# Rotary exchange by DMA instead of a DVE shuffle, in a macaron block on eight cores

## Chip, cores, metric

One Trainium2 chip, all 8 cores, one launch. The batch of 16 sequences is split: each core takes two whole sequences of 256 tokens and has its own copy of the weights, so the cores exchange nothing. The metric is the device time in microseconds of the slowest core. Engines: PE (TensorE), DVE (VectorE), ACT (ScalarE), POOL (GpSimd), and SP (SyncE), whose queue issues every DMA of this kernel.

## Reference

All in float32. `x` is 16 x 256 x 128. Three sublayers follow each other; the first and the last are the same feed-forward layer with the same weights:

```python
x = x + 0.5 * ffn(layernorm(x))
x = x + retention(layernorm(x))
x = x + 0.5 * ffn(layernorm(x))
```

`ffn` is itself an attention with a mixture of experts behind it:

```python
xn = rmsnorm(x, gamma1)
q, k, v = (xn @ w + b for w, b in ...)                # 16 heads of 64
q, k = rope(q), rope(k)                               # pairs of neighbours (2i, 2i+1) are rotated
attn = softmax(causal(q @ k.T / 8))
attn_out = (attn @ v) @ o_w + o_b + xn
an = rmsnorm(attn_out, gamma2)
gates = top3(softmax(an @ router_w + router_b))       # 31 experts
routed = sum_e gates_e * (gelu(an @ re_w1[e] + re_b1[e]) @ re_w2[e] + re_b2[e])
return shared_mlp(an) + routed + an + attn_out
```

The rotation is `x1 * cos - x2 * sin` and `x1 * sin + x2 * cos` for the two members of a pair.

## The kernel before, in words

**Layers.** The code calls them FFN0, RET and FFN1. Each has a projection and attention part; FFN0 and FFN1 then run 64 expert items (32 for each of the core's two sequences). Every engine has its program written out by hand in one block, and engines meet at semaphores only. Products with weights are made in three passes (high part, low part, low part of the activations), so every weight has to be split into a high and a low part once, in FFN0.

**Units.** The attention of FFN0 and FFN1 goes over 16 units; a unit is one pair of heads of one sequence. Its q and k stand transposed in one PSUM bank: 128 partitions (2 heads x 64) by 512 columns (256 of q, 256 of k). The two members of a rotary pair lie on neighbouring partitions 2i and 2i+1. All q and k projections of units 3 and later go through one bank, `proj_ps`.

**The order of a unit `u` in its engines' loops** (each engine runs its own `attention(layer)`):
- PE (L1032): `masks(u)` (waits for the exponentials of unit u-2), `turned(u-3)` (transposes the normalised probabilities, L1003), `context(u-4)`, `scores(u)` (L989, waits for the rotated q and k), then `pair(u+3)`, the projection of a later unit, which waits until the bank of unit u+2 has been read.
- DVE (L1462): reciprocal of the sums of unit u-1, row maxima of unit u (L1471, L1472), `rotate(u+3)` (L1430), and in FFN0 the low part of one piece of weights (L1369).
- ACT (L760): copies the transposed probabilities of unit u-3 and the context of unit u-4 out of PSUM, for some units adds the bias to q and k of unit u+3 (`biased`, L705), in FFN0 makes the high part of one piece of weights, then the four exponentials of unit u.
- POOL (L581): normalises the probabilities of unit u-1 (L590, four instructions), adds the two halves of the rotation of unit u+3 (`rotated`, L549), and in FFN0 at every fourth unit makes the low part of a piece of weights (L534).

So a unit's q and k are rotated three units before they are used (`QKS = 3`, three buffers `qk_tile`). The table `made_beside` (L130) says which unit is made beside which; the last one, unit 15, is made beside unit 13.

**The rotation before.** DVE writes `swapped`, the tile with neighbouring partitions exchanged, with a shuffle; multiplies the tile by a cosine table and `swapped` by a sine table that carries the sign; POOL adds the two. For units in `BY_ACT` (L65) and for units 0 to 2, ACT has first put the biased q and k into SBUF, and DVE works there. For the others DVE reads PSUM: the shuffle, then two products (one for q, one for k, each 256 columns with the bias as a scalar) from PSUM with the cosine (L1446), then two products of the SBUF tile `swapped` with the sine (L1451).

**SP's queue before.** At L499 SP goes through `STREAM`, 16 pieces of expert weights (256 KB, two of 192). Each is loaded into one of six raw buffers, and a piece waits until the piece that had its buffer has been split. Before piece 8 stand the constants `late` (L474): `ow`, `decay`, `rcos`, `rsin`, `rwo`, together 2.3 MB:

```python
if c == C_PIECES - 2:
    for m in late:
        sp.dma_start(W[m][:, :], ins[m]).then_inc(s_late, 16)
before = [k for k in range(c) if SLOT_OF[k] == SLOT_OF[c]]
if before:
    sp.wait_ge(*low_at(STREAM[before[-1]]))
```

Pieces 3, 7, 11 and 15 are split by POOL, the others by DVE. Buffers repeat like this: piece 6 after piece 0, 7 after 1, 8 after 2, 9 after 3, 10 after 4, 11 after 5, 12 after 10, 13 after 11, and so on. ACT needs piece u-1 in its loop u.

Of the kernel before, what the change touches and what calls it, by code (L numbers as in the profile page):

```python
# [36 lines left out]
HP = HEADS // 2  # L37
# [24 lines left out]
NH = 16  # L62
PAIRS = 14
QKS = 3
BY_ACT = {FFN0: (3, 4, 6, 8, 10), FFN1: tuple(range(4, UNITS, 2))}  # L65


class Signal:
# [46 lines left out]
SLOTS = C_SLOTS + 2  # L115
# [69 lines left out]
def build(nc, x_in, ins, out):  # L185
    ctx = ExitStack()
    with ctx:
# [56 lines left out]
        e_tile = [E_[:, k * T:(k + 1) * T] for k in range(8)]  # L244
        two = lambda ap: ap.rearrange("p (c s) -> p c s", c=2)

        qk_tile, swap_tile = e_tile[0:QKS], e_tile[QKS:QKS + 2]

        rqk_tile = e_tile
        rswap_tile = e_tile[RET_EARLY:2 * RET_EARLY] + [G[:, (u % 2) * T:(u % 2 + 1) * T] for u in range(RET_EARLY, RUNITS)]  # L250
# [66 lines left out]

        def by_act(layer, u):

            return layer != RET and (u < QKS or u in BY_ACT[layer])  # L320

        side_bank = lambda n: (proj_ps, ctx_ps)[n % 2][:, :]
        h_ps = lambda e: (four[0], four[1], pt_ps[1])[e % 3][:, 0:SEQ]
# [38 lines left out]

        v_acc, v_out = signal("v_acc", 2 * TT, 2 * TT), signal("v_out", 2 * TT, 2 * TT)
        qk_acc = signal("qk_acc", UNITS, RUNITS)
        reads = lambda layer, by: sum(by_act(layer, u) == by for u in range(RUNITS if layer == RET else UNITS))
        qk_read_act = Signal(sem("qk_read_act"), [reads(layer, True) for layer in range(3)])
        qk_read_dve = Signal(sem("qk_read_dve"), [reads(layer, False) for layer in range(3)])
        qk_swap, qk_mul, qk_rot = signal("qk_swap", UNITS, RUNITS), signal("qk_mul", UNITS, RUNITS), signal("qk_rot", UNITS, RUNITS)
        s_acc = signal("s_acc", UNITS, RUNITS)
        mx, p_exp, p_inv, p_norm = signal("mx", UNITS), signal("p_exp", UNITS), signal("p_inv", UNITS), signal("p_norm", UNITS)  # L370
        pt, pt_out = signal("pt", UNITS), signal("pt_out", UNITS)
# [106 lines left out]
        @block.sync  # L478
        def _(sp):

            sp.dma_start(xin[:, slots_of[0], :], x_v[:, slots_of[0], :]).then_inc(s_xin[0], 16)
            sp.dma_start(pos, ins["pos"]).then_inc(s_first, 16)
            sp.dma_start(W["cols"][:, :], ins["cols"]).then_inc(s_first, 16)
            sp.dma_start(raw["wq"][:, 0:FIRST_COLS], ins["wq"][:, 0:FIRST_COLS]).then_inc(s_weight["wq"], 16)
            sp.dma_start(W["identf"][:, :], ins["identf"]).then_inc(s_identf, 16)
            sp.dma_start(raw["wk"][:, 0:FIRST_COLS], ins["wk"][:, 0:FIRST_COLS]).then_inc(s_weight["wk"], 16)
            sp.dma_start(to_pairs, ins["to_pairs"]).then_inc(s_spread, 16)
            sp.dma_start(xin[:, slots_of[1], :], x_v[:, slots_of[1], :]).then_inc(s_xin[1], 16)
            sp.dma_start(raw["wv"][:, 0:PIECE], ins["wv"][:, 0:PIECE]).then_inc(s_weight["wv"], 16)
            sp.dma_start(mask_in, ins["maskneg"]).then_inc(s_mask, 16)  # L490
            sp.dma_start(raw["wv"][:, PIECE:FEAT], ins["wv"][:, PIECE:FEAT]).then_inc(s_weight["wv_rest"], 16)
            sp.dma_start(raw["wq"][:, FIRST_COLS:FEAT], ins["wq"][:, FIRST_COLS:FEAT]).then_inc(s_weight["wq_rest"], 16)
            sp.dma_start(raw["wk"][:, FIRST_COLS:FEAT], ins["wk"][:, FIRST_COLS:FEAT]).then_inc(s_weight["wk_rest"], 16)
            for dst, n in small_consts:
                sp.dma_start(dst, ins[n]).then_inc(s_small, 16)
            for n, _, _ in SMALL_WEIGHTS:
                sp.dma_start(raw[n], ins[n]).then_inc(s_weight["small"], 16)

            for c, (n, a, b) in enumerate(STREAM):  # L499
                if c == C_PIECES - 2:  # L500
                    for m in late:
                        sp.dma_start(W[m][:, :], ins[m]).then_inc(s_late, 16)
                before = [k for k in range(c) if SLOT_OF[k] == SLOT_OF[c]]
                if before:
                    sp.wait_ge(*low_at(STREAM[before[-1]]))
                sp.dma_start(raw_of(STREAM[c]), like_raw(STREAM[c], ins[n][:, a:b])).then_inc(s_stream[SLOT_OF[c]], 16)

            sp.wait_ge(s_acc.sem, s_acc.at(FFN0, UNITS))
            sp.wait_ge(*low_at(STREAM[[c for c in range(len(STREAM)) if SLOT_OF[c] == C_SLOTS][-1]]))
            for n, a, b in RETAINING:  # L510
                sp.dma_start(raw_of((n, a, b)), ins[n][:, a:b]).then_inc(s_weight["ret"], 16)
            for g in range(CB):
                sp.wait_ge(x_new.sem, x_new.at(FFN1, g + 1))
                sp.dma_start(out_v[:, slots_of[g], :], xout[:, slots_of[g], :]).then_inc(s_out, 16)
            sp.wait_ge(s_out, 16 * CB)

        @block.gpsimd
        def _(pool):
# [829 lines left out]
        def _(dve):  # L1348
# [26 lines left out]
            def table(tb):  # L1375
                return tb[:, :].unsqueeze(1).broadcast_to((P, 2, SEQ))
# [53 lines left out]
            def rotate(layer, u):  # L1430

                tile, swapped = qk_tile[u % QKS], swap_tile[u % 2]
                if u >= 2:
                    dve.wait_ge(qk_rot.sem, qk_rot.at(layer, u - 1))
                if layer == RET:
                    for i in range(3):
                        rotate_step(u, i)
                    return
                if not by_act(layer, u):

                    hp = unit(u)[1]
                    ps, tile, swapped = two(qk_ps(layer, u)), two(tile), two(swapped)
                    dve.wait_ge(qk_acc.sem, qk_acc.at(layer, u + 1))
                    dve.stream_shuffle(swap_tile[u % 2], qk_ps(layer, u), swap).then_inc(qk_swap.sem, 1)
                    for c, bias in enumerate((qbh[:, hp:hp + 1], col("kb", hp))):
                        last = dve.scalar_tensor_tensor(out=tile[:, c, :], in0=ps[:, c, :], scalar=bias, in1=cosT[:, :],  # L1446
                                                        op0=ALU.add, op1=ALU.mult)
                    last.then_inc(qk_read_dve.sem, 1)
                    dve.wait_ge(qk_swap.sem, qk_swap.at(layer, u + 1))
                    for c, bias in enumerate((qbh[:, HP + hp:HP + hp + 1], col("kbs", hp))):  # L1450
                        last = dve.scalar_tensor_tensor(out=swapped[:, c, :], in0=swapped[:, c, :], scalar=bias, in1=sinT[:, :],  # L1451
                                                        op0=ALU.add, op1=ALU.mult)
                    last.then_inc(qk_mul.sem, 1)
                else:
                    dve.wait_ge(*qk_read(layer, u))
                    dve.stream_shuffle(swapped, tile, swap).then_inc(qk_swap.sem, 1)
                    dve.wait_ge(qk_swap.sem, qk_swap.at(layer, u + 1))
                    dve.tensor_tensor(two(tile), two(tile), table(cosT), ALU.mult)
                    dve.tensor_tensor(two(swapped), two(swapped), table(sinT), ALU.mult).then_inc(qk_mul.sem, 1)  # L1459


# [329 lines left out]
```

## Time and profile before

| what | value |
| --- | --- |
| median of 3 runs | 361.13 us (360.56 to 361.31) |
| profiled execution, its own time | 361.4 us |
| its span on the slowest core | 359.4 us |
| spans of the 8 cores | 357.5 to 359.4 us |
| mean granted TensorE clock of the cores | 0.979 to 0.988 |
| attention of FFN0 (scores of unit 0 to the last output product) | about 18 to 98 us |
| retention, and experts of FFN0 before it | about 98 to 215 us |
| attention of FFN1 | about 221 to 295 us |
| experts of FFN1 | about 295 to 358 us |
| DMA bytes moved on a core | 11.37 MB |

The span is the time from the first to the last instruction on the core; the time of the run has 2.0 us more around it. "Idle before" in a row is the time in which the engine had nothing to run, with the instruction that ended it. A granted clock of 1.00 is the full 2.4 GHz, 0.50 is 1.2 GHz. A landing time runs from the issue of a DMA to its last byte.

### The profile page before, as it was taken

To read this page: it belongs to the slowest core of one execution; us is meant where nothing else is said; L and a number is where in the kernel's file an instruction comes from. 1 tells how busy PE (TensorE), PEld (TensorE's weight loads), DVE (VectorE), ACT (ScalarE), POOL (GpSimd) and SP (SyncE) were. 2 spreads that over 40 slices of the span, in tenths; PEclk is the share of its full clock that TensorE was granted. 3 is DMA by queue.
4 is the path that set the end of the run, shared out by engine and by line. 5 is a ranking of instruction groups with operands and counts; after the bars stand their busy time and mean duration, and the time that the engine had idled before them with its cause. 6 is when DMAs were issued, how large, how long until landed. Compare 5 with 4: busy or idle time off the path is not lost.

```text
span 359.4 us, 7733 instructions; the slowest of 8 cores (357.5 to 359.4 us)
## 1 busy us (share of the span) xinstructions
PE 328.2 (91%) x2656; PEld 283.9 (79%) x2656; DVE 282.9 (79%) x771; ACT 265.8 (74%) x738; POOL 222.7 (62%) x318
## 2 busy tenths in 40 slices
PE   8767989799899999999998988999999999899995
PEld 8546767688788898987887887677878787899994
DVE  3898989958467999997699559699985547697885
ACT  3767988869678998673476576598995877888882
POOL 2346899999616776563257654479999633355442
PEclk9989899999999999999999999699999999999999
DMA  6920661012600000000000000000000000000000
GB/s 145 229 88 20 185 207 31 0 32 83 177 0 0 3 3 0 2 2 1 2 2 0 3 0 0 2 1 2 2 1 3 2 0 2 0 4 3 15 2 15
DMA packets 8918, 11.37 MB, mean 32 GB/s; under 512 B 1456, under 2 KB 6448, under 8 KB 8752
## 3 DMA queue, kind: packets, MB, share of 16 engines
q1 hardware_dynamic: 8880, 10.88, 11.1%
q8 instruction: 21, 0.34, 0.4%
q14 instruction: 17, 0.14, 0.1%
HBM read 10.62 MB, written 0.26 MB: 30 GB/s over the span
## 4 chain that ended last, share of the span: by engine, by line
PE 43%; DVE 21%; ACT 13%; POOL 12%; issue 6%; DMA 2%; SPq 1%; POOLq 0%; DVEq 0%; ACTq 0%
POOL G L590 6%; PE scores L928 6%; PE bank L928 5%; PE transposes L1137 4%; PE transposes L928 4%; PE bank L959 4%; POOL E L549 4%; PE bank L1137 3%; PE scores L989 3%; PE scores L1128 3%; DVE V L1567 3%; PE transposes L1003 3%; DVE gated L1571 2%; PE bank L1016 2%; ACT V L796 2%
## 5 line engine op out<-in xcount | busy, mean ns | idle before, releaser
L590 POOL TENSOR_SCALAR G<-G,rinv 128x128 f32<-128x128 f32 (+1 forms) x128 | 67.6, 545 | 2.8 <-DVE rinv L1466 2.8
L549 POOL TENSOR_TENSOR E<-E 128x512 f32<-128x512 f32 x34 | 44.4, 1306 | 30.6 <-DVE E L1459 20.6
L740 ACT ACTIVATE G<-scores,negm 128x128 f32<-128x128 f32 (+1 forms) x128 | 52.2, 423 | 13.9 <-DVE negm L1472 13.8
L1567 DVE TENSOR_TENSOR V<-V,scores 128x256 f32<-128x256 f32 x124 | 50.3, 414 | 11.0 <-PE scores L1128 8.9
L1571 DVE TENSOR_TENSOR gated<-V,gated 128x256 fp32r<-128x256 f32 x88 | 49.9, 571 | 0.3 <-ACT gated L811 0.3
L796 ACT ACTIVATE V<-scores,c_cols 128x256 f32<-128x256 f32 x86 | 40.2, 474 | 9.4 <-PE scores L928 7.7
L612 POOL TENSOR_SCALAR gated<-V 128x256 fp32r<-128x256 f32 x32 | 15.8, 494 | 50.3 <-DVE V L1567 50.2
L811 ACT ACTIVATE gated<-V 128x256 fp32r<-128x256 f32 x96 | 39.5, 413 | 8.3 <-DVE V L1567 8.1
L1128 PE MATMUL scores<-gates,sel 128*128 128x256 f32 x124 | 35.7, 295 | 3.2 <-DVE V L1567 2.8
L989 PE MATMUL scores<-E 64*128 64x128 f32 x384 | 31.5, 299 | 2.5 <-POOL E L549 2.5
L1137 PE MATMUL transposes<-gated,hi_rew 128*128 128x256 f32 x124 | 33.1, 288 | 0.8 <-POOL gated L617 0.8
L617 POOL TENSOR_TENSOR gated<-V,gated 128x256 fp32r<-128x256 f32 x40 | 32.4, 820 | 0.0
L989 PEld LDWEIGHTS scores<-E 64*128 64x128 f32 x384 | 25.2, 196 | 8.9 <-issue 5.6
L1137 PE MATMUL bank<-gated,hi_rew 128*128 128x256 f32 x124 | 31.3, 287 | 1.0 <-POOL gated L617 1.0
L1003 PE MATMUL transposes<-c_identf,G 128*128 128x128 f32 x192 | 27.3, 279 | 5.2 <-POOL G L590 3.6
L724 ACT ACTIVATE PT<-transposes 128x768 f32<-128x768 f32 x32 | 26.3, 823 | 3.1 <-PE transposes L1003 3.0
L1003 PEld LDWEIGHTS transposes<-c_identf,G 128*128 128x128 f32 x192 | 21.4, 142 | 8.5 <-POOL G L590 6.7
L1128 PEld LDWEIGHTS scores<-gates,sel 128*128 128x128 f32 x124 | 22.9, 188 | 6.5 <-DVE V L1567 6.3
L740 ACT ACTIVATION_READ_ACCUMULATOR G<-scores,negm 128x1 f32 x128 | 26.6, 207 | 0.0
L928 PE MATMUL scores<-actH,hi_rew 128*128 128x256 f32 x84 | 24.4, 291 | 1.3 <-ACT V L796 0.9
L1137 PEld LDWEIGHTS transposes<-gated,hi_rew 128*128 128x128 f32 x124 | 23.4, 189 | 1.6 <-POOL gated L617 1.6
L1137 PEld LDWEIGHTS bank<-gated,hi_rew 128*128 128x128 f32 x124 | 22.9, 189 | 1.8 <-POOL gated L617 1.6
(312 smaller groups left out, 1043.9 us busy)
## 6 DMA issues: line engine op xcount, KB each, us to landing
C<-in_rew SPq DMA_DIRECT2D x8, 256.0 KB, 5.6
E<-in_rew SPq DMA_DIRECT2D x4, 256.0 KB, 2.8
c_decay<-in_decay SPq DMA_DIRECT2D x1, 1024.0 KB, 7.8
G<-in_wv SPq DMA_DIRECT2D x2, 256.0 KB, 6.1
c_ow<-in_ow SPq DMA_DIRECT2D x1, 512.0 KB, 5.3
c_rwo<-in_rwo SPq DMA_DIRECT2D x1, 512.0 KB, 9.3
N<-in_rew SPq DMA_DIRECT2D x2, 256.0 KB, 2.7
E<-in_rwv SPq DMA_DIRECT2D x2, 256.0 KB, 5.4
```

The lines of the kernel that those rows point to most:

```text
L549: pool.tensor_tensor(dst, dst, swapped, ALU.add).then_inc(qk_rot.sem, 1)
L590: last = pool.tensor_scalar(w, w, rinv[:, n % NPB, q, h:h + 1], 1.0, ALU.mult, ALU.mult)
L740: last = act.activation(prob[:, u % NPB, h, a:b], S[u % 2][:, h, a:b], ACT.Exp, bias=negm[:, u % 2, q, h:h + 1], accum_out=rsum[:, u % NPB ...
L796: act.activation(hsb[e % NH], h_ps(e), ACT.Gelu, bias=col("shb1") if k == 0 else col("reb1", k - 1)).then_inc(h_out.sem, 1)
L811: act.activation(gated_hi[e % PAIRS], hsb[e % NH], ACT.Copy).then_inc(hi_out_act.sem, 1)
L928: last = pe.matmul(dst, w if tok is None else y, y if tok is None else w, start=k == 0, stop=k == 2)
L989: last = pe.matmul(S[u % 2][:, h, at:at + P], qk[r, 0, q_at:q_at + P], qk[r, 1, k_at:k_at + P], start=False, stop=at == 2 * P)
L1003: last = pe.transpose(pt_ps[h][:, q * P:(q + 1) * P], w[:, q * P:(q + 1) * P], W["identf"][:, :])
L1128: pe.matmul(gate_ps(e), sel[:, k - 1:k].broadcast_to((PARTS * SLOT, P)), gT[:, batch[g]], start=True, stop=True).then_inc(gb_acc.sem, 1)
L1137: last = pe.matmul(y_ps[g], weights[n][:, at:at + P], h, start=(k, j) == (0, 0), stop=(k, j) == (EXPERTS, 2))
L1567: dve.tensor_tensor(hsb[e % NH], hsb[e % NH], gate_ps(e), ALU.mult).then_inc(hg_out.sem, 1)
L1571: dve.tensor_tensor(gated_lo[e % PAIRS], hsb[e % NH], gated_hi[e % PAIRS].bitcast(F32), ALU.subtract)\
```

## The change

Units 1 to 15 of FFN0 and FFN1 exchange partitions by DMA. DVE first multiplies by the sine, into a new tile `turn_tile` (L247 adds two 128 x 512 buffers), then by the cosine. When the sine product is there, SP issues two DMAs: even rows of `turn_tile` go to the odd rows of `swap_tile`, and the odd ones to the even rows (64 rows of 2 KB each). POOL waits for both and subtracts. The sine table has the sign of the partition that it is read on, so the exchanged product arrives with the opposite sign; hence a subtraction. Unit 0 keeps the shuffle. `BY_ACT` goes: from unit 3 on, DVE reads q and k from PSUM in all four products, and ACT adds no bias there. The bank of a unit counts as read after the cosine product, which is now last. The retention layer keeps its shuffle.

SP's program is written anew, since the swaps have to stand in its queue between the pieces of the stream:

```diff
-BY_ACT = {FFN0: (3, 4, 6, 8, 10), FFN1: tuple(range(4, UNITS, 2))}
...
-            return layer != RET and (u < QKS or u in BY_ACT[layer])
+            return layer != RET and u < QKS
...
+            def swap_pairs(layer, u):
+
+                sp.wait_ge(qk_mul.sem, qk_mul.at(layer, u + 1))
+                if u >= 2:
+                    sp.wait_ge(qk_rot.sem, qk_rot.at(layer, u - 1))
+                for odd in range(2):
+                    sp.dma_start(swap_tile[u % 2][odd::2, :], turn_tile[u % 2][1 - odd::2, :]).then_inc(s_swapped[u % 2], 16)
+
+            def stream(c):
+                n, a, b = STREAM[c]
                 if c == C_PIECES - 2:
                     for m in late:
                         sp.dma_start(W[m][:, :], ins[m]).then_inc(s_late, 16)
...
+            for c in range(SLOTS):
+                stream(c)
+            for u in range(1, UNITS):
+                swap_pairs(FFN0, u)
+                for c in {UNITS - 2: (12, 13), UNITS - 1: (14, 15)}.get(u, (u + 2,)):
+                    if SLOTS <= c < (12 if u < UNITS - 2 else len(STREAM)):
+                        stream(c)
...
+            for u in range(1, UNITS):
+                swap_pairs(FFN1, u)
...
+                if by_dma(layer, u):
+                    pool.wait_ge(qk_cos.sem, qk_cos.at(layer, u + 1))
+                    pool.wait_ge(*swapped_by_dma(layer, u))
+                    pool.tensor_tensor(dst, dst, swapped, ALU.subtract).then_inc(qk_rot.sem, 1)
+                    return
...
+                if by_dma(layer, u) and u >= 3:
+                    dve.wait_ge(*swapped_by_dma(layer, u - 2))
...
-                    dve.stream_shuffle(swap_tile[u % 2], qk_ps(layer, u), swap).then_inc(qk_swap.sem, 1)
-                    for c, bias in enumerate((qbh[:, hp:hp + 1], col("kb", hp))):
-                        last = dve.scalar_tensor_tensor(out=tile[:, c, :], in0=ps[:, c, :], scalar=bias, in1=cosT[:, :],
-                                                        op0=ALU.add, op1=ALU.mult)
-                    last.then_inc(qk_read_dve.sem, 1)
-                    dve.wait_ge(qk_swap.sem, qk_swap.at(layer, u + 1))
-                    for c, bias in enumerate((qbh[:, HP + hp:HP + hp + 1], col("kbs", hp))):
-                        last = dve.scalar_tensor_tensor(out=swapped[:, c, :], in0=swapped[:, c, :], scalar=bias, in1=sinT[:, :],
-                                                        op0=ALU.add, op1=ALU.mult)
-                    last.then_inc(qk_mul.sem, 1)
+                    for dst, by in ((turn, sinT), (tile, cosT)):
+                        for c, bias in enumerate((qbh[:, hp:hp + 1], col("kb", hp))):
+                            last = dve.scalar_tensor_tensor(out=two(dst)[:, c, :], in0=ps[:, c, :], scalar=bias, in1=by[:, :],
+                                                            op0=ALU.add, op1=ALU.mult)
+                        last.then_inc((qk_mul if by is sinT else qk_cos).sem, 1)
+                elif by_dma(layer, u):
+                    dve.wait_ge(*qk_read(layer, u))
+                    dve.tensor_tensor(two(turn), two(tile), table(sinT), ALU.mult).then_inc(qk_mul.sem, 1)
+                    dve.tensor_tensor(two(tile), two(tile), table(cosT), ALU.mult).then_inc(qk_cos.sem, 1)
```

`by_dma(layer, u)` is true for units 1 to 15 of FFN0 and FFN1; `s_swapped` are two semaphores, one for each parity of `u`. In FFN0 SP thus issues, after pieces 0 to 5: swaps 1 to 4, piece 6, swap 5, piece 7, swap 6, the late constants and piece 8, swap 7, piece 9, swap 8, piece 10, swap 9, piece 11, swaps 10 to 14, pieces 12 and 13, swap 15, pieces 14 and 15.

## Rows read from the trace of the kernel before

**Rows 1.** The page: busy us, share of the span, instructions of each engine.
```profile
PE 328.2 (91%) x2656; PEld 283.9 (79%) x2656; DVE 282.9 (79%) x771; ACT 265.8 (74%) x738; POOL 222.7 (62%) x318
```

**Rows 2.** Busy time by stretch: stretch, length, busy us by engine, clock, DMA share.
```profile
34.00:37.00 3.00, 0.59 (x6) 0.59 (x6) 3.00 (x9) 2.01 (x9) 1.62 (x4) 1.00 0.30 87
38.00:41.00 3.00, 3.00 (x18) 1.97 (x18) 2.96 (x7) 3.00 (x11) 3.00 (x5) 0.50 0.43 122
...
238.00:268.00 30.00, 29.76 (x283) 23.41 (x284) 27.95 (x69) 26.79 (x93) 29.64 (x43) 1.00 0.01 2
```

**Rows 3.** Timeline of PE in FFN1: scores of units 5, 6 and 12.
```profile
244.31 0.94 PE L989 MATMUL scores<-E 64*128 64x128 f32 x12
...
247.78 0.94 PE L989 MATMUL scores<-E 64*128 64x128 f32 x12
...
269.29 0.94 PE L989 MATMUL scores<-E 64*128 64x128 f32 x12
```

**Rows 4.** Timeline of PE in FFN0: transposes, scores of unit 7, transposes, scores of 12.
```profile
50.78 0.87 PE L1003 MATMUL transposes<-c_identf,G 128*128 128x128 f32 x6 [1.05 <-POOL G L590]
...
52.40 0.94 PE L989 MATMUL scores<-E 64*128 64x128 f32 x12
...
54.34 0.87 PE L1003 MATMUL transposes<-c_identf,G 128*128 128x128 f32 x6
...
72.90 0.94 PE L989 MATMUL scores<-E 64*128 64x128 f32 x12
```

**Rows 5.** Waits: who waited for whom, us in total, times, longest.
```profile
PE transposes L1003 <- POOL G L590: 3.6, 5, 1.2
```

**Rows 6.** Timeline of POOL in FFN0: rotation, weight split, normalisation; a normalisation later.
```profile
45.21 1.29 POOL L549 TENSOR_TENSOR E<-E 128x512 f32<-128x512 f32 x1
46.46 1.28 POOL L534 TENSOR_TENSOR lo_rew<-C,hi_rew 128x512 fp32r<-128x512 f32 x1
47.70 3.03 POOL L590 TENSOR_SCALAR G<-G,rinv 128x128 f32<-128x128 f32 x4
...
81.06 1.62 POOL L590 TENSOR_SCALAR G<-G,rinv 128x128 f32<-128x128 f32 x4
```

**Rows 7.** Instructions on tile E: count, duration ns min/median/max, first and last start.
```profile
L712 ACT ACTIVATE E<-bank,qbh x17: 457/474/491, 13.2 to 267.3; 128x256 f32<-128x256 f32 x17
...
L1444 DVE STREAM_SHUFFLE E<-bank x15: 716/734/747, 34.9 to 277.6; 128x512 f32<-128x512 f32 x15
L1446 DVE SCALAR_TENSOR_TENSOR E<-bank,qbh,CS x15: 455/461/471, 35.5 to 278.2; 128x256 f32<-128x256 f32 x15
...
L1451 DVE SCALAR_TENSOR_TENSOR E<-E,qbh,CS x15: 468/543/946, 36.3 to 279.0; 128x256 f32<-128x256 f32 x15
```

**Rows 8.** SP's queue in FFN0: start, us, line, what is issued.
```profile
38.20 0.47 SPq L502 DMA_DIRECT2D c_ow<-in_ow  x1
...
40.80 0.43 SPq L502 DMA_DIRECT2D c_rwo<-in_rwo  x1
41.55 6.60 SPq L506 DMA_DIRECT2D C<-in_rew  x2
```

**Rows 9.** DMA issues near 38 to 41, 41.5, 54, 357 us: count, KB, us to landing.
```profile
c_rwo<-in_rwo SPq DMA_DIRECT2D x1, 512.0 KB, 9.3
...
c_rcos<-in_rcos SPq DMA_DIRECT2D x1, 128.0 KB, 7.9
...
C<-in_rew SPq DMA_DIRECT2D x1, 256.0 KB, 9.2
...
N<-in_rew SPq DMA_DIRECT2D x1, 256.0 KB, 2.6
...
out_x<-N SPq DMA_DIRECT2D x1, 128.0 KB, 1.8
```

**Rows 10.** Timeline of DVE in FFN0: first maximum of unit 3, rotation of unit 6.
```profile
37.76 0.38 DVE L1471 TENSOR_REDUCE negm<-scores 128x2 f32<-128x256 f32 x1
...
38.68 0.71 DVE L1456 STREAM_SHUFFLE E<-E 128x512 f32<-128x512 f32 x1
```

More of the change, by code:

```diff
@@ L245, in build @@
         two = lambda ap: ap.rearrange("p (c s) -> p c s", c=2)
-        qk_tile, swap_tile = e_tile[0:QKS], e_tile[QKS:QKS + 2]
+        qk_tile, swap_tile, turn_tile = e_tile[0:QKS], e_tile[QKS:QKS + 2], e_tile[6:8]
         rqk_tile = e_tile
@@ L364, in build @@
         qk_acc = signal("qk_acc", UNITS, RUNITS)
+        by_dma = lambda layer, u: layer != RET and u > 0
+        s_swapped = [sem(f"s_swapped{j}") for j in range(2)]
         reads = lambda layer, by: sum(by_act(layer, u) == by for u in range(RUNITS if layer == RET else UNITS))
         qk_read_act = Signal(sem("qk_read_act"), [reads(layer, True) for layer in range(3)])
-        qk_read_dve = Signal(sem("qk_read_dve"), [reads(layer, False) for layer in range(3)])
-        qk_swap, qk_mul, qk_rot = signal("qk_swap", UNITS, RUNITS), signal("qk_mul", UNITS, RUNITS), signal("qk_rot", UNITS, RUNITS)
+        qk_read_dve = signal("qk_read_dve", 0, RUNITS)
+        qk_swap, qk_mul, qk_rot = signal("qk_swap", 1, RUNITS), signal("qk_mul", UNITS, RUNITS), signal("qk_rot", UNITS, RUNITS)
+        qk_cos = signal("qk_cos", UNITS)
         s_acc = signal("s_acc", UNITS, RUNITS)
@@ L394, in qk_read @@
         def qk_read(layer, u):
+            if layer != RET and not by_act(layer, u):
+                return qk_cos.sem, qk_cos.at(layer, u + 1)
             by = by_act(layer, u)
@@ L398, in qk_read, with swapped_by_dma @@
             return signal_.sem, signal_.at(layer, sum(by_act(layer, n) == by for n in range(u + 1)))
+        def swapped_by_dma(layer, u):
+            before = sum(by_dma(l, n) for l in range(layer) for n in range(UNITS) if n % 2 == u % 2)
+            return s_swapped[u % 2], 32 * (before + sum(by_dma(layer, n) for n in range(u + 1) if n % 2 == u % 2))
         def high_done(layer, e):
@@ L497, in _ @@
                 sp.dma_start(raw[n], ins[n]).then_inc(s_weight["small"], 16)
-            for c, (n, a, b) in enumerate(STREAM):
+            def swap_pairs(layer, u):
[6 more added lines that the diff above has]
+                n, a, b = STREAM[c]
                 if c == C_PIECES - 2:
@@ L1432, in rotate @@
                 tile, swapped = qk_tile[u % QKS], swap_tile[u % 2]
-                if u >= 2:
+                if u >= 2 and not by_dma(layer, u):
                     dve.wait_ge(qk_rot.sem, qk_rot.at(layer, u - 1))
@@ L1438, in rotate @@
                     return
+                turn = turn_tile[u % 2]
+                if by_dma(layer, u) and u >= 3:
+                    dve.wait_ge(*swapped_by_dma(layer, u - 2))
                 if not by_act(layer, u):
                     hp = unit(u)[1]
-                    ps, tile, swapped = two(qk_ps(layer, u)), two(tile), two(swapped)
+                    ps = two(qk_ps(layer, u))
                     dve.wait_ge(qk_acc.sem, qk_acc.at(layer, u + 1))
-                    dve.stream_shuffle(swap_tile[u % 2], qk_ps(layer, u), swap).then_inc(qk_swap.sem, 1)
-                    for c, bias in enumerate((qbh[:, hp:hp + 1], col("kb", hp))):
-                        last = dve.scalar_tensor_tensor(out=tile[:, c, :], in0=ps[:, c, :], scalar=bias, in1=cosT[:, :],
-                                                        op0=ALU.add, op1=ALU.mult)
-                    last.then_inc(qk_read_dve.sem, 1)
-                    dve.wait_ge(qk_swap.sem, qk_swap.at(layer, u + 1))
-                    for c, bias in enumerate((qbh[:, HP + hp:HP + hp + 1], col("kbs", hp))):
-                        last = dve.scalar_tensor_tensor(out=swapped[:, c, :], in0=swapped[:, c, :], scalar=bias, in1=sinT[:, :],
-                                                        op0=ALU.add, op1=ALU.mult)
-                    last.then_inc(qk_mul.sem, 1)
+                    for dst, by in ((turn, sinT), (tile, cosT)):
[7 more added lines that the diff above has]
+                    dve.tensor_tensor(two(tile), two(tile), table(cosT), ALU.mult).then_inc(qk_cos.sem, 1)
                 else:
@@ L1457, in rotate @@
                     dve.wait_ge(qk_swap.sem, qk_swap.at(layer, u + 1))
-                    dve.tensor_tensor(two(tile), two(tile), table(cosT), ALU.mult)
+                    dve.tensor_tensor(two(tile), two(tile), table(cosT), ALU.mult).then_inc(qk_cos.sem, 1)
                     dve.tensor_tensor(two(swapped), two(swapped), table(sinT), ALU.mult).then_inc(qk_mul.sem, 1)
```

## The prediction

> **What bounds the kernel now.** I read the page's busy times first, then busy time by stretch, then the timelines of PE, POOL and DVE inside the two feed-forward attentions, and last SP's queue with its transfers. Over the span PE is the busiest engine [rows 1]. In the second attention (FFN1, the stretch from 238 to 268 us) PE works 29.76 of 30 us at the full granted clock, and POOL 29.64 [rows 2]: two engines are full at once. From the scores of unit 5 to those of unit 6 PE needs 3.47 us, and seven units take 24.98 us [rows 3], where seven times 3.47 is 24.3. So only 0.7 us can be won there by freeing POOL or DVE; PE's own work is the floor.
>
> In the first attention (FFN0) it is different. From the scores of unit 7 at 52.40 to those of unit 12 at 72.90 a unit takes 4.10 us [rows 4], 0.63 over the floor. PE stands before the transposes (`turned`, L1003) and waits for POOL's normalisation (L590), 3.6 us in 5 waits, nearly all of it here [rows 5]. POOL runs without a gap: a rotation add of 1.29, a weight split of 1.28, a normalisation of 3.03; at 81.06, while DVE reads PSUM, the same four instructions take 1.62 [rows 6]. What slows them is visible on DVE: the products that read two SBUF tiles have a median of 543 ns, those that read PSUM 461 ns [rows 7]. The gain on offer is thus about 3.6 us in FFN0 and 0.7 in FFN1.
>
> **The change part by part.** *DVE.* In each of 26 units (u from 3 to 15, two layers) a shuffle of 734 ns goes, and all four products read PSUM at 461 [rows 7]. A unit that DVE already read from PSUM falls from about 2.2 us to 1.56 (four times 0.39, its distance from the next). Units 1 and 2 lose the shuffle too. DVE is not what PE waits for in the steady stretch, so this is worth nothing by itself.
>
> *ACT.* The bias copies of 11 units go, 474 ns and its like for each [rows 7]. ACT's cover is PE's 3.47 us a unit; worth 0, and it would cost 0 if put back.
>
> *POOL.* Its normalisation no longer meets DVE products on two SBUF tiles: 3.03 goes towards 1.62. That is the gain above, if nothing else holds POOL. The subtraction costs what the addition did.
>
> *The new wait.* POOL's `rotated` now waits for two DMAs on SP's queue. Behind that wait stand, in order, the weight split and the next normalisation, and PE's `turned` waits for the latter, with scores and the next pair queued behind it. Price in a quiet queue: the second issue starts some 0.45 us after the first (issues take 0.43 to 0.47 [rows 8]), then one 128 KB transfer; each DMA here is 64 rows of 2 KB, also 128 KB. No row shows SBUF to SBUF. The nearest is the output, 128 KB in 1.8 us; a 256 KB load took 2.6 [rows 9]. That bounds the latency at 2.3 and 3.1; I take 2.5, near the row of equal size. Does PE feel it? Round the loop: transposes to the end of scores 2.56 [rows 4], maxima 0.92 [rows 10], two products 0.85, the latency, POOL's subtraction 1.27 and normalisation 1.62, some 0.1 of hand-over: 7.3 plus latency, shared by three units (the rotation runs three units ahead). At 3.47 a unit there is room for a latency of 3.1. At 2.5 the cost is 0.
>
> The first of two weighings stands here. The Trainium skill (DMA: Bandwidth & Descriptors, Rules for kernel authors) says that two transfers to separate halves of the partitions share the same engines and run after each other, and advises one transfer instead, which speaks against this change. By it the pair behaves like 256 KB plus one issue, 3.05 us: still just inside the room, so the sum stands, but the rival on latency below gets more weight.
>
> *Start of FFN1.* Two shuffles leave DVE's chain, but POOL's square root for the second half (`entered`) stands behind `rotated(1)`, which now lands 0.5 to 0.9 later. Bounds -1.0 and +0.9; I take 0.
>
> *SP's queue in FFN0: the decisive place.* The weight stream now stands between swaps. Piece 6 follows swap 4, piece 7 swap 5, and before piece 8, behind swap 6, come the five late constants, 2.3 MB. Swap 7 is queued behind all that. What does that queue do today? The constants are issued from 38.20 to 40.80 [rows 8]; a 128 KB table behind the 1 MB one takes 7.9 us to land, the last constant 9.3, and piece 8, issued at 41.55, takes 9.2 and lands at 50.7, where the same size takes 2.6 in a quiet queue [rows 8, 9]. A transfer waits for those issued before it.
>
> Now the same for swap 7. Unit 6's rotation starts at 38.68 [rows 10]; 0.62 earlier, since unit 5's is shorter; its first two products end at 38.9, two issues bring SP to 39.7, so the constants start 1.5 later than today and piece 8 lands at 52.2. Swap 7, ready since about 43, lands behind it with 0.26 MB more, about 1.0 us at the 210 to 290 GB/s of that burst: 53.2. POOL, blocked until then, does the subtraction (1.27), the weight split (1.27), the normalisation (1.62): 57.4, where PE started those transposes at 50.78 [rows 4]: 6.6 us late.
>
> There is a second step. Piece 9 waits for that weight split (55.7), and swap 8 stands behind piece 9 on SP: issued about 56.1, landing near 55.7 + 2.7 + 1.0 = 59.4. POOL then ends the next normalisation at 62.3; PE today starts its transposes at 54.34: 8.0 late. From there PE runs at its floor: 1.62 to the scores, four units of 3.47, 15.5 in all, where today takes 18.56 to 72.90. That gives back 3.1. FFN0 ends 4.9 us late. The low granted clock that follows a long idle of PE (0.59 us of work in 34 to 37, then clock 0.50 in 38 to 41 [rows 2]) falls on the wait for this second swap and is hidden by it.
>
> The later swaps 14 and 15 stand ahead of pieces 12 to 15 and about 1 us of margin covers them.
>
> **Sum.** +4.9 in FFN0, -0.7 in FFN1: +4.2. The profiled execution took 361.4 us (span 359.4 and 2.0 around it): 365.6. The median of the runs is 361.13, 0.3 less: 365.3.
>
> **Rivals.** *A, no queueing (faster).* If swap 7 overtook the constants, POOL would wait some 2.5 us as everywhere else, and both gains would come: 361.13 - 3.6 - 0.7 = 356.8. For it: nothing here shows an SBUF to SBUF transfer behind loads. Against it: the 128 KB table's 7.9 us [rows 9]. The second weighing: the Trainium skill (same page, Queues, rings and completion order) says that completion is not first in, first out per issuing engine; by it a swap could finish early, and this time, 356.8, would result. The rows bear that out poorly. Chance 0.14.
>
> *B, the exchange takes longer.* With a latency of 4.0 (strided partitions, two transfers on one set of engines) the loop is (7.3 + 4.0)/3 = 3.77 a unit. FFN1's seven units take 26.4 in place of 24.3, +2.1, and FFN0 regains 1.9 in place of 3.1, +1.2: 368.6. It decides from 3.1 on. Chance 0.15.
>
> *C, POOL's relief does not come.* If normalisations stay near 3 us, DVE's remaining splits of weights being the cause, nothing is regained and FFN1 stays: 365.3 + 3.1 + 0.7 = 369.1. Against: 1.62 is seen where DVE reads PSUM [rows 6]. Chance 0.06.
>
> *D, a short stall.* If the constants drain by 48 or so, the stall is about 3 us and FFN0's regained time pays for it: 361 to 362. Chance 0.05.
>
> **How the numbers follow.** My forecast has 0.60 and its own range is 362.8 to 367.5 (queue speed 210 to 290 GB/s, the start of FFN1). The range for 8 in 10 takes in D, the forecast and B: 361.0 to 369.2; A is left out below. A measurement of this kernel can tell about 0.2% (0.7 us). Faster: A and a little, 0.16. Same: D, 0.05. Slower: 0.79.
>
> **What would show it.** In the changed profile: no shuffle in either attention outside unit 0; POOL normalisations near 1.62; PE's period in FFN1 near 3.47; the constants issued after swap 6; swap 7 with a landing of 8 to 10 us, POOL idle about that long near 44 to 53, and PE idle before the transposes of unit 4. The forecast is wrong if swap 7 lands within 3 us of its issue, or if PE's period in FFN1 rises above 3.6.

## Result, and the profile after

The changed kernel takes 368.66 us (median), the kernel before beside it 360.85 us: a ratio of 1.021, 95% interval 1.0188 to 1.0233. One of its four runs, 384.75 us, was in a slower state with a lower clock on four cores; the ratio leaves it out, and the other three have a median of 367.64. The kernel is slower, as forecast, and by more than the forecast: on the median shown ahead of the prediction the ratio gives 368.7, where 365.3 was said. That lies outside the forecast's own range, which ended at 367.5, and inside the wider one, 361.0 to 369.2. The profiled execution took 367.64 us, with a span of 365.9; the sum had 365.6 for that time, 2.0 too little.

The page of the kernel after: busy times, two groups of POOL's instructions (busy us, mean ns, idle before), and one row of DMA issues (us to landing).

```profile
PE 327.0 (89%) x2656; PEld 283.6 (78%) x2656; DVE 265.7 (73%) x733; ACT 258.7 (71%) x716; POOL 210.4 (57%) x318
...
L579 POOL TENSOR_TENSOR E<-E 128x512 f32<-128x512 f32 x30 | 38.2, 1276 | 44.4 <-DMA E<-E 44.4
...
L623 POOL TENSOR_SCALAR G<-G,rinv 128x128 f32<-128x128 f32 (+1 forms) x128 | 54.7, 447 | 0.4 <-DVE rinv L1501 0.4
...
E<-E SPq DMA_DIRECT2D x60, 128.0 KB, 2.1
```

Every engine that the change was to relieve has less to do: DVE from 282.9 to 265.7 us, ACT from 265.8 to 258.7, POOL from 222.7 to 210.4 [rows 1]. POOL's normalisation (L623, before L590) is back to 447 ns an instruction. And POOL now stands idle for 44.4 us before its subtraction, waiting for DMAs. The waits that end at PE:

```profile
PE transposes L1036 <- POOL G L623: 13.3, 7, 9.3
```

It was 3.6 us in 5 waits [rows 5]. One wait of 9.3 us is new. Where it comes from, in the order in which it happens; first SP's queue (start, us, what is issued):

```profile
38.65 2.86 SPq L514 DMA_DIRECT2D E<-E  x2
41.55 0.57 SPq L520 DMA_DIRECT2D c_ow<-in_ow  x1
...
44.12 0.55 SPq L520 DMA_DIRECT2D c_rwo<-in_rwo  x1
44.71 0.76 SPq L524 DMA_DIRECT2D C<-in_rew  x1
45.56 1.13 SPq L514 DMA_DIRECT2D E<-E  x2
57.14 0.39 SPq L524 DMA_DIRECT2D C<-in_rew  x1
57.62 1.09 SPq L514 DMA_DIRECT2D E<-E  x2
```

The DMAs issued from 44 to 46 us, with their landing times:

```profile
c_rwo<-in_rwo SPq DMA_DIRECT2D x1, 512.0 KB, 9.1
C<-in_rew SPq DMA_DIRECT2D x1, 256.0 KB, 9.1
...
E<-E SPq DMA_DIRECT2D x1, 128.0 KB, 8.2
```

The timeline of POOL:

```profile
44.38 1.62 POOL L623 TENSOR_SCALAR G<-G,rinv 128x128 f32<-128x128 f32 x4
54.62 1.26 POOL L579 TENSOR_TENSOR E<-E 128x512 f32<-128x512 f32 x1 [8.62 <-DMA E<-E]
55.85 1.26 POOL L562 TENSOR_TENSOR lo_rew<-C,hi_rew 128x512 fp32r<-128x512 f32 x1
57.09 1.93 POOL L623 TENSOR_SCALAR G<-G,rinv 128x128 f32<-128x128 f32 x4
60.94 1.27 POOL L579 TENSOR_TENSOR E<-E 128x512 f32<-128x512 f32 x1 [1.93 <-DMA E<-E]
62.19 1.62 POOL L623 TENSOR_SCALAR G<-G,rinv 128x128 f32<-128x128 f32 x4
```

The timeline of PE: scores of unit 6, transposes of unit 4, scores of unit 7, transposes of unit 5, scores of unit 8, then the next wait, and the scores of unit 12.

```profile
47.67 0.94 PE L1022 MATMUL scores<-E 64*128 64x128 f32 x12
...
59.07 1.54 PE L1036 MATMUL transposes<-c_identf,G 128*128 128x128 f32 x6 [9.32 <-POOL G L623]
...
62.03 1.65 PE L1022 MATMUL scores<-E 64*128 64x128 f32 x12
...
65.09 0.82 PE L1036 MATMUL transposes<-c_identf,G 128*128 128x128 f32 x6
...
66.65 0.94 PE L1022 MATMUL scores<-E 64*128 64x128 f32 x12
...
76.83 0.87 PE L1036 MATMUL transposes<-c_identf,G 128*128 128x128 f32 x6 [1.16 <-POOL G L623]
...
82.43 0.94 PE L1022 MATMUL scores<-E 64*128 64x128 f32 x12
```

Read the three together. Swap 7 is issued at 45.56, behind the five constants and piece 8, and the subtraction that waits for it starts at 54.62. The weight split and the normalisation stand behind that subtraction, and PE, done with unit 6, does nothing until 59.07. Before, the corresponding transposes and scores stood at 50.78, 52.40 and 54.34 [rows 4]. From the scores of unit 6 to those of unit 8 it takes 18.98 us, on the profiled core of before 8.30.

PE's own speed behind the stall, by stretch (length, busy us of each engine, granted clock, DMA share, GB/s):

```profile
51.00:59.00 8.00, 0.00 (x0) 0.00 (x0) 3.10 (x6) 0.44 (x2) 4.38 (x6) 0.71 0.37 133
59.00:62.00 3.00, 2.93 (x14) 1.93 (x14) 0.00 (x0) 0.81 (x1) 1.07 (x2) 0.50 0.91 264
62.00:64.00 2.00, 2.00 (x16) 1.75 (x15) 0.27 (x1) 0.99 (x2) 1.98 (x6) 0.50 0.66 199
```

PE has no work from 51 to 59, then runs at 1.2 GHz from 59 to 64: the same transposes take 1.54 in place of 0.87, the scores 1.65 in place of 0.94.

In FFN1 the scores of units 0, 5 and 6:

```profile
231.61 0.94 PE L1022 MATMUL scores<-E 64*128 64x128 f32 x12
...
251.16 0.94 PE L1022 MATMUL scores<-E 64*128 64x128 f32 x12
254.63 0.94 PE L1022 MATMUL scores<-E 64*128 64x128 f32 x12
```

From unit 5 to unit 6 it takes 3.47, as before [rows 3], and yet FFN1 gained more than 3 us: units 0 to 12 took 44.5 us on this core and 47.8 on the profiled core of before. The gain sits at the start, in units 0 to 2: 7.5 us here and 11.1 before. Between the scores of unit 0 and those of unit 1 PE waits for DVE, twice in the kernel before, once in the kernel after:

```profile
224.58 0.30 PE L934 MATMUL bank<-c_identf,N 128*128 128x128 f32 x1 [1.27 <-DVE N L1395]
225.69 0.47 PE L934 MATMUL bank<-c_identf,N 128*128 128x128 f32 x1 [0.81 <-DVE N L1395]
```

```profile
234.81 0.49 PE L967 MATMUL bank<-c_identf,N 128*128 128x128 f32 x2 [1.35 <-DVE N L1428]
```

For all runs below, one table: time between the scores of two units, worked out from the timelines of PE of all eight cores of each profiled execution, as the median over the cores, in us. The cores of one execution differ: in 6 to 8 they lie between 8.3 and 10.4 before, and between 16.3 and 19.0 after. e4 and e7 run FFN0 as before does and have 8.3 and 8.5 there, so less than about 0.7 us in this column is no difference.

| kernel | FFN0 0 to 1 | 0 to 6 | 6 to 8 | 8 to 12 | 12 to 15 | FFN1 0 to 12 |
| --- | --- | --- | --- | --- | --- | --- |
| before | 6.0 | 29.8 | 9.0 | 16.9 | 13.4 | 46.6 |
| after | 7.9 | 30.3 | 17.8 | 15.8 | 14.5 | 44.0 |
| e1 constants moved away | 7.5 | 29.9 | 9.7 | 15.8 | 14.6 | 44.5 |
| e2 constants by ACT | 7.5 | 37.5 | 8.3 | 15.8 | 14.7 | 44.5 |
| e3 shuffle, PSUM products | 6.1 | 28.9 | 7.8 | 15.4 | 13.4 | 45.6 |
| e4 DMA in FFN1 alone | 6.0 | 29.7 | 8.3 | 16.9 | 13.4 | 44.2 |
| e5 after, stall filled | 7.5 | 29.2 | 17.2 | 15.8 | 13.4 | 44.0 |
| e6 shuffle in FFN0, DMA in FFN1 | 6.1 | 29.0 | 7.8 | 15.5 | 13.4 | 44.1 |
| e7 before, start of FFN1 filled | 6.0 | 29.8 | 8.5 | 16.9 | 13.4 | 45.4 |
| e8 e1 and unit 1 by shuffle | 6.3 | 27.8 | 9.5 | 15.8 | 14.9 | 44.2 |

### The profile page after: what moved, and what is told of

Read it like the earlier page. It is cut to its first block, busy times and chain, and to the rows that moved or that the text cites. A ratio compares the mean times of both kernels' runs of the same rounds, so it can differ in the third digit from the quotient of the medians.

```text
span 365.9 us, 7777 instructions; the slowest of 8 cores (361.3 to 365.9 us)
## 1 busy us (share of the span) xinstructions
PE 327.0 (89%) x2656; PEld 283.6 (78%) x2656; DVE 265.7 (73%) x733; ACT 258.7 (71%) x716; POOL 210.4 (57%) x318
## 3 DMA queue, kind: packets, MB, share of 16 engines
q1 hardware_dynamic: 13680, 18.75, 17.2%
## 4 chain that ended last, share of the span: by engine, by line
PE 49%; DVE 18%; ACT 9%; POOL 9%; DMA 7%; issue 6%; SPq 1%; POOLq 0%; DVEq 0%; ACTq 0%
DMA E<-E 7%; PE bank L961 6%; PE scores L961 6%; PE scores L1022 5%; PE transposes L1170 4%; PE transposes L1036 4%; PE bank L992 4%; PE transposes L961 4%; PE bank L1049 4%; PE bank L1170 3%; POOL G L623 3%; POOL E L579 3%; PE scores L1161 3%; DVE V L1602 3%; DVE gated L1606 2%
## 5 line engine op out<-in xcount | busy, mean ns | idle before, releaser
L773 ACT ACTIVATE G<-scores,negm 128x128 f32<-128x128 f32 (+1 forms) x128 | 52.2, 422 | 19.1 <-DVE negm L1507 18.9
L579 POOL TENSOR_TENSOR E<-E 128x512 f32<-128x512 f32 x30 | 38.2, 1276 | 44.4 <-DMA E<-E 44.4
L1602 DVE TENSOR_TENSOR V<-V,scores 128x256 f32<-128x256 f32 x124 | 50.3, 413 | 11.1 <-PE scores L1161 8.9
L623 POOL TENSOR_SCALAR G<-G,rinv 128x128 f32<-128x128 f32 (+1 forms) x128 | 54.7, 447 | 0.4 <-DVE rinv L1501 0.4
L645 POOL TENSOR_SCALAR gated<-V 128x256 fp32r<-128x256 f32 x32 | 15.8, 494 | 49.8 <-DVE V L1602 49.7
L1036 PE MATMUL transposes<-c_identf,G 128*128 128x128 f32 x192 | 27.6, 281 | 14.5 <-POOL G L623 13.3
L1161 PE MATMUL scores<-gates,sel 128*128 128x256 f32 x124 | 35.5, 294 | 3.1 <-DVE V L1602 2.8
L1482 DVE SCALAR_TENSOR_TENSOR E<-bank,qbh,CS 128x256 f32<-128x256 f32 x52 | 24.9, 478 | 11.1 <-DMA E<-E 6.1
L1506 DVE TENSOR_REDUCE negm<-scores 128x2 f32<-128x256 f32 x32 | 13.3, 417 | 23.8 <-PE scores L1022 23.7
```

Source lines behind the costliest of these rows:

```text
L579: pool.tensor_tensor(dst, dst, swapped, ALU.subtract).then_inc(qk_rot.sem, 1)
L623: last = pool.tensor_scalar(w, w, rinv[:, n % NPB, q, h:h + 1], 1.0, ALU.mult, ALU.mult)
L773: last = act.activation(prob[:, u % NPB, h, a:b], S[u % 2][:, h, a:b], ACT.Exp, bias=negm[:, u % 2, q, h:h + 1], accum_out=rsum[:, u % NPB ...
L1036: last = pe.transpose(pt_ps[h][:, q * P:(q + 1) * P], w[:, q * P:(q + 1) * P], W["identf"][:, :])
L1161: pe.matmul(gate_ps(e), sel[:, k - 1:k].broadcast_to((PARTS * SLOT, P)), gT[:, batch[g]], start=True, stop=True).then_inc(gb_acc.sem, 1)
L1602: dve.tensor_tensor(hsb[e % NH], hsb[e % NH], gate_ps(e), ALU.mult).then_inc(hg_out.sem, 1)
```

## Experiments

The theory after the result: swap 7 waits for the bytes of the constants, which costs some 9 us of FFN0; PSUM products free POOL; FFN1 gains because PE keeps its clock at the start. Rivals: the order on SP's queue alone makes swap 7 late; the transfer itself is slow; the gain of FFN1 is DVE's. Each ratio is to runs of the kernel before on the same chip: 361.02 us beside e1 to e4, 361.77 beside e5 to e8.

**e1: the constants out of the way.** `ow` is issued after swap 3, the other four after the retention weights, each with a wait of its own ahead of its first reader.

```diff
-                if c == C_PIECES - 2:
-                    for m in late:
-                        sp.dma_start(W[m][:, :], ins[m]).then_inc(s_late, 16)
...
                 swap_pairs(FFN0, u)
+                if u == 3:
+                    sp.dma_start(W["ow"][:, :], ins["ow"]).then_inc(s_ow, 16)
...
+            for m in late:
+                sp.dma_start(W[m][:, :], ins[m]).then_inc(s_late, 16)
```

> The changed kernel with the five late constants taken out of the place between swaps 6 and 7: ow is issued right after swap 3, when the queue is empty, the other four behind the weights of the retention layer. If swap 7 waits for the constants in its queue (my theory), the idle time of 9.3 us before the transposes of unit 4 is gone and the time falls from 368 to about 358: FFN0 within 1 us of the kernel before, and FFN1 3 to 4 us shorter than before. If the exchange is too slow in every unit of FFN0 (the rival on latency), the 10 us are spread over the units and the time stays at 365 or more.

Measured: 360.6 us against 361.02, ratio 0.9986 (0.9973 to 0.9998). Units 6 to 8 fall from 17.8 to 9.7 us. So the constants in front of swap 7 are what makes the changed kernel slower than before. But it stays above the 358 expected: 1.5 us are left at the start (0 to 1) and 1.2 at the end (12 to 15), and FFN1 gains 2.1 us by the table, not 3 to 4.

**e2: the constants on another queue.** They are issued from ACT's queue, after the exponentials of unit 3; no swap has them ahead on SP's queue.

```diff
-                if c == C_PIECES - 2:
-                    for m in late:
-                        sp.dma_start(W[m][:, :], ins[m]).then_inc(s_late, 16)
...
+                    if layer == FFN0 and u == 3:
+                        for m in late:
+                            act.dma_start(W[m][:, :], ins[m]).then_inc(s_late, 16)
```

> The changed kernel with the same constants at about the same time, but issued from ACT's queue after the exponentials of unit 3. If it is the order in SP's queue that holds swap 7 back, the swap now lands in 3 to 5 us and the time is 358 to 361. If it is the load of 2.3 MB on the DMA engines, whichever queue it comes from, the swap still lands after some 8 us and the time stays above 365.

Measured: 367.24 us, ratio 1.0168 (1.015 to 1.0186). The stall only came a unit earlier (0 to 6: 37.5 us). Busy time by stretch, then the swap issued at 39.50 with its landing time:

```profile
44.00:48.00 4.00, 2.71 (x28) 1.96 (x26) 1.31 (x4) 4.00 (x18) 0.00 (x0) 1.00 0.97 324
48.00:52.00 4.00, 0.00 (x0) 0.00 (x0) 1.90 (x5) 0.59 (x4) 1.78 (x3) 0.61 0.85 320
```

```profile
E<-E SPq DMA_DIRECT2D x2, 128.0 KB, 9.3
```

With the constants on another queue the swap took 9.3 us, while the DMA engines were busy for 0.97 of the time. Three of the five constants were even issued after its first DMA, from 39.64 on. The rival of order alone falls. The Trainium skill (DMA: Bandwidth & Descriptors, Issuing engines are not separate DMA queues) says that transfers started by different engines run on the same 16 DMA engines and interleave there; the trace agrees, 9.3 us here and 8.2 behind SP's own constants.

**e3: products from PSUM, but no transfer.** DVE shuffles the sine product, POOL subtracts; SP moves no swap.

```diff
+                    dve.wait_ge(qk_mul.sem, qk_mul.at(layer, u + 1))
+                    dve.stream_shuffle(swapped, turn, swap).then_inc(qk_swap.sem, 1)
...
-                    pool.wait_ge(*swapped_by_dma(layer, u))
+                    pool.wait_ge(qk_swap.sem, qk_swap.at(layer, u + 1))
```

> The other half of the change alone: all four products read PSUM from unit 3 on, ACT adds no bias there, POOL subtracts, but the exchange stays on DVE, as a shuffle of the sine product; no swap goes by DMA. If DVE's products on two SBUF tiles are what slows POOL, the normalisations fall to about 1.62 a unit here too and PE's 3.6 us of waits for them shrink to about 1; DVE then needs some 3.75 us a unit in FFN0 (four products 1.56, shuffle 0.6, maxima and reciprocal 1.0, a weight split 0.6), so FFN0 gains about 2 us, FFN1 0.5 to 3: 356.5 to 359. If only taking the shuffle off DVE brings anything, it stays at 361 within 0.7.

Measured: 357.02 us, ratio 0.9888 (0.987 to 0.9906). POOL's normalisation on the page of this kernel:

```profile
L619 POOL TENSOR_SCALAR G<-G,rinv 128x128 f32<-128x128 f32 (+1 forms) x128 | 54.8, 446 | 2.8 <-DVE rinv L1499 2.8
```

446 ns with all shuffles kept, as after without them (447), and PE's waits for POOL's normalisation fall from 3.6 us to 1.6. So the relief of POOL does not come from the exchange. It comes with the products that read PSUM, and the trace of before shows it instruction by instruction: of 512 normalising instructions on its eight cores 128 took more than 450 ns, and each of these ran beside a DVE product or weight split of two SBUF tiles; those beside a shuffle alone took 372 ns in the mean, those beside a bias copy of ACT 374. The Trainium skill (SBUF — State Buffer, Who interferes with whom) says that a VectorE instruction with two SBUF inputs contends with a GpSimd instruction that reads SBUF; these rows agree. FFN0 gains 3.4 us by the table (units 0 to 12: 52.2 in place of 55.6), or 2.8 against the 55.0 of e4 and e7.

**e4: the exchange by DMA in FFN1 alone,** FFN0 as before, with its copies by ACT.

```diff
-        by_dma = lambda layer, u: layer != RET and u > 0
+        by_dma = lambda layer, u: layer == FFN1 and u > 0
...
+                    if layer == FFN0:
+                        tile, swapped = two(tile), two(swapped)
+                        dve.stream_shuffle(swap_tile[u % 2], qk_ps(layer, u), swap).then_inc(qk_swap.sem, 1)
```

> The exchange by DMA in FFN1 alone; FFN0 rotates as in the kernel before, with its order of SP's queue. On the slowest cores the changed kernel enters FFN1 10.1 us late and leaves it 6.5 late. If these 3.6 us are a gain of FFN1 itself, the time is about 357.5. If FFN1 gains only what I forecast, 0.7, it is 360.3.

Measured: 358.84 us, ratio 0.994 (0.9922 to 0.9958), between the two times expected. In FFN1, where nothing else loads the DMA engines, the change is worth 2.2 us; units 0 to 12 fall from 46.6 to 44.2.

**e5: the stall filled.** After, with matmuls of no use on PE in the wait.

```diff
+                if (layer, n) == (FFN0, 4):
+                    pe.wait_ge(pt_out.sem, pt_out.at(layer, n))
+                    for _ in range(76):
+                        pe.matmul(pt_ps[0][:, 0:2 * P], g2[:, 0, :], g2[:, 0:2, :], start=True, stop=True)
                 pe.wait_ge(p_norm.sem, p_norm.at(layer, n + 1))
```

> After, with 76 idle-filling matmuls (written to a transposes bank that is overwritten next) on TensorE in the wait before the transposes of unit 4. If the half clock behind the stall is a price of its own (scores of unit 7 came 2.96 us behind these transposes at the half clock and 1.62 at the full one, and those of unit 8 up to 4.62 us later where 3.47 is the floor): 1.3 to 2.5 us faster than after, 366.2 to 367.4. If the next normalisation (it ended at 63.8, 1.3 us ahead of TensorE on the profiled core, 0.2 us on core 0) stands right behind it: scores 7 at 60.7, but the transposes of unit 5 not before 63.8, so 0 to 1.2 us faster, 367.5 to 368.7. The stall itself stays at 9 us in both.

Measured: 367.05 us, ratio to before 1.0157 (1.0114 to 1.02). The transposes of units 4 and 5 in the timeline of PE of core 1, the core that was profiled in after:

```profile
58.64 0.88 PE L1040 MATMUL transposes<-c_identf,G 128*128 128x128 f32 x6 [0.66 <-POOL G L623]
...
63.67 0.88 PE L1040 MATMUL transposes<-c_identf,G 128*128 128x128 f32 x6 [1.34 <-POOL G L623]
```

At full clock the transposes take 0.88, and PE then waits 1.34 us for the next normalisation: the second swap stands right behind. Units 6 to 8 gain only 0.6 us (17.8 to 17.2), which is within the spread. So the low clock was mostly hidden. The time itself lies in the range expected for the first reading (a price of its own), not for this one, and does not decide between them: the intervals of this ratio and of after's overlap, and 1.1 us came at the end of FFN0 (12 to 15: 13.4 in place of 14.5), where swap 15 landed in time on all eight cores. Its first DMA took 1.9 to 2.0 us there and 2.3 to 2.4 in after; piece 13 had gone out 2.1 to 2.3 us ahead of it, in after 1.0 to 2.0. That fits the load under way, but no run tests it.

**e6: the better half of each.** FFN0 as in e3, FFN1 as after.

```diff
-        by_dma = lambda layer, u: layer != RET and u > 0
+        by_dma = lambda layer, u: layer == FFN1 and u > 0
+        after_sine = lambda layer, u: layer == FFN0 and u > 0
...
+                    if after_sine(layer, u):
+                        dve.wait_ge(qk_mul.sem, qk_mul.at(layer, u + 1))
+                        dve.stream_shuffle(swapped, turn, swap).then_inc(qk_swap.sem, 1)
```

> The first feed-forward attention multiplies from PSUM and exchanges the sine product by shuffle (no transfer), the second exchanges by DMA as in after. If the two parts add: e3 gained some 3.1 us up to unit 15 of FFN0, and e4 2.2 to 2.6 us in FFN1, so 355.3 (354.8 to 356.2). If the gain of FFN1 hangs on what came ahead of it (a late or disturbed FFN0): about 357.

Measured: 355.15 us, ratio 0.9834 (0.9801 to 0.9867). The parts add: units 0 to 12 take 52.0 us in FFN0 and 44.1 in FFN1. This version beats both kernels. Beside e3 it also shows what the exchange by DMA does in FFN1, since only that differs: 44.1 in place of 45.6. With the shuffles, and PSUM products all the same, PE waits twice for DVE at the start of FFN1, 1.62 and 0.87 us on the profiled core of e3, and the clock falls on all eight cores; without them it waits once, about 1.4 us, and the clock falls on one.

**e7: the start of FFN1 filled,** in the kernel before.

```diff
+                    if (layer, n, g) == (FFN1, 0, 1):
+                        for _ in range((12, 6)[k]):
+                            pe.matmul(ctx_ps[:, 2 * P:4 * P], g2[:, 0, :], g2[:, 0:2, :], start=True, stop=True)
                     pe.wait_ge(n_z.sem, n_z.at(layer, n * TT + t + 1))
```

> Before, with 12 and 6 idle-filling matmuls on TensorE at the start of FFN1, where it waits for the normalised x of the second half. Clock theory (the extra gain of FFN1 in after is that TensorE keeps the full clock there): the cores that took 46.5 to 47.8 us from scores 0 to scores 12 of FFN1 take about 45.3 like core 1, and the slowest core gains 2 us: 359.0 (358.3 to 359.6). Rival, VectorE's shuffles set that start: 361 or, with the fill in the way, slower, up to 362; in both VectorE stays busy all through 222 to 226.

Measured: 359.74 us, ratio 0.9955 (0.9931 to 0.9979). Busy time by stretch at the start of FFN1, of this kernel and then of the kernel before:

```profile
224.00:226.00 2.00, 1.85 (x17) 1.65 (x15) 2.00 (x4) 0.00 (x0) 1.33 (x1) 1.00 0.00 0
226.00:228.00 2.00, 1.96 (x18) 1.50 (x19) 2.00 (x6) 1.63 (x8) 0.00 (x0) 1.00 0.00 0
```

```profile
224.00:226.00 2.00, 0.61 (x3) 0.39 (x4) 2.00 (x5) 0.00 (x0) 1.30 (x1) 0.90 0.00 0
226.00:228.00 2.00, 2.00 (x15) 1.47 (x13) 1.86 (x5) 1.79 (x8) 0.00 (x0) 0.50 0.00 0
```

Before, PE had 0.61 us of work from 224 to 226 and its clock then stood at 0.50. With the hole filled it stays at 1.00, and all eight cores take 45.4 to 45.5 us, where before they spread from 45.3 to 47.8. The low clock is thus worth 1.2 us in the middle and 2.4 on the slowest core. The rest, from 45.4 to 44.0, is not the clock. Half of it lies in units 0 to 2 (8.2 us here, 7.5 after), where PE waits once for DVE in place of twice. The other half lies in units 2 to 12 (37.2 here, 36.5 after). There e3, with all its shuffles, takes 35.5, so this half does not need the exchange; whether the first half does, no run separates.

**e8: e1, and unit 1 of FFN0 by shuffle.**

```diff
-        by_dma = lambda layer, u: layer != RET and u > 0
+        by_dma = lambda layer, u: layer != RET and u > (1 if layer == FFN0 else 0)
...
-                swap_pairs(FFN0, u)
+                if by_dma(FFN0, u):
+                    swap_pairs(FFN0, u)
```

> e1 (late constants out of the way) with unit 1 of FFN0 exchanged by shuffle as in before. If what e1 still lost sits at the start of FFN0 (swap 1 lands 3.5 us after issue, behind the first pieces of the stream; scores 0 to 1 took 8.3 us there and 6.0 before): 358.3 (357.8 to 359.0). If it sits in the later waits for swaps (0.3 to 1.8 us at units 4 to 6 and 15): 360 to 360.6, as e1.

Measured: 357.96 us, ratio 0.9911 (0.9877 to 0.9945). The start is back to 6.3 us and units 0 to 6 to 27.8, 2.1 us less than in e1, so swap 1 behind the first pieces of the stream was most of what e1 had lost. What it still lacks against e6 lies where swaps meet the stream: units 6 to 8 (9.5 against 7.8) and 12 to 15 (14.9 against 13.4).

## Why the prediction was right and where it missed

**Right: the mechanism of the slowdown.** Constants ahead of swap 7, POOL blocked with the split and the normalisation behind it, PE idle before the transposes of unit 4, then a second step by piece 9 and swap 8. e1 removes the constants and the stall goes.

**Right: POOL's relief and the period of FFN1.** 447 ns; 3.47 us a unit in most units. Rival C falls by e3, rival B by the landing times (2.1 us in the median; the second of a pair lands about 2.1 + 0.55 = 2.65 after the first issue, where 2.5 was taken) and by the unchanged period. Rival A falls by the 8.2 us of swap 7, and rival D by the length of the stall.

**The queue, in part.** "A transfer waits for those issued before it" gave a landing close to the measured one (53.2; the subtraction that waits for it started at 54.62), but e2 shows that the order on one queue is not needed for it: with 2.3 MB on another queue, part of them issued later, the swap is as late. The Trainium skill (DMA: Bandwidth & Descriptors, Queues, rings and completion order) says that completion is not first in, first out per issuing engine. The same section says that the increment of a DMA's semaphore lands only after every earlier write of that DMA engine. Rival A took too much from the first of these. No swap here finished early: 8.2 us and 9.3 us in the two runs.

**Missed in size: the stall.** To the scores of unit 8 the sum had +8.0; on the profiled cores it is 18.98 - 8.30 = +10.7, in the medians of all cores 17.8 in place of 9.0, so part of the miss belongs to these two cores. The second issue of swap 6 held SP until 41.5, so the constants went out at 41.55 and not at 39.7, and with the normalisation at 1.93 the first step came at 59.07 in place of 57.4. The second normalisation ended at 63.8 in place of 62.3, and PE reached it 1.3 late, at the low clock. The step "hidden by it" failed there by those 1.3; e5 puts it at 0.6 in the median, within the spread.

**Missed: the time given back.** "From there PE runs at its floor" was to return 3.1 us up to unit 12. Units 8 to 12 took 15.8 in place of 16.9 in the medians (15.78 against 16.95 on the profiled cores), not 13.9: a wait of 1.16 for POOL stands before the transposes at 76.83, behind a weight split. A wait of 1.18 stood at that place before, so this part of the 3.6 us on offer did not come. Even e3 and e6, with no swap in FFN0, take 15.4 to 15.5. This floor was FFN1's, where POOL has no weights to split.

**Missed: the two ends of FFN0.** Swap 1 was not priced at all; units 0 to 1 went from 6.0 to 7.9 in the medians. The "about 1 us of margin" of swap 15 was not there: units 12 to 15 took 14.2 against 13.4 on the profiled cores.

**Missed: both terms of FFN1.** The start, taken at 0 with -1.0 as its end, is -3.6 on the profiled cores (units 0 to 2, 7.5 in place of 11.1) and -2.2 in the medians. Without the shuffles PE waits for DVE once, and the clock does not fall. The low clock had been read in FFN0 [rows 2] and not looked for here. The 0.7 of the steady stretch did not come: units 5 to 12 took 24.98 us before and 24.96 after on the profiled cores, 25.0 and 24.8 in the medians. After, a normalisation late by 0.43 stands there, behind a swap for which POOL waited 1.54. So the new wait, priced at 0, took most of this gain; e3, without swaps, takes 24.3.

The sum, on the profiled cores, by the spans: 0 to 6 +1.2, 6 to 8 +10.7, 8 to 12 -1.2, 12 to 15 +0.7, FFN1 -3.3, and -1.7 that is no part of these: after's core reached unit 0 1.2 us sooner (16.50 against 17.69; in the medians 16.9 against 16.8, so the change did not do this), and 0.5 is retention and the tail. Together, before rounding, +6.5, from 359.4 to 365.9. Two errors of some 2.6 us, the stall's and FFN1's, went against each other, so it is in part luck that the sum came within 2.3 us of this difference.

## What to carry to other kernels

A short transfer on the path that sets the end is priced by the load on the DMA engines in its time, whichever queue issued it (8.2 and 9.3 us here, 2.1 in the median of all swaps); move the bulk load, or keep that exchange on an engine until the loads are through. Where a change has several parts, build each alone: here the products from PSUM made both attentions faster, and the DMAs made the first slower and the second faster. A hole in PE costs more than its length when the clock falls behind it, so look for holes at the start of every layer, and take a floor from the stage that it is to be used in.

## What the runs showed of the hardware that was not expected

An issue of a DMA can itself block: the second of swap 6 kept SP until 41.51, 2.86 us for two issues that take 1.09 elsewhere. Two waits of PE of 1.26 and 0.81 us with 0.30 of work between them, at the start of FFN1, were followed by the half clock on seven of the eight cores of the kernel before; one wait of 1.3 to 1.4, in the seven kernels with the exchange by DMA in FFN1, on 3 of 56 cores. So the same kernel ran its first twelve units of FFN1 in 45.3 us on one core and 47.8 on another.
